# Layer 1 of a two-layer model: D times u as a TensorE product with a diagonal matrix, the gate's product on VectorE, and a new order of the middle batches

### Which function is being tuned?

```python
def _L1_attn_ref(x, W_in, conv_w, conv_b, W_x, W_dt, b_dt, A_log, D_param, W_out):
    xz = jnp.einsum('btm,im->bti', x, W_in)
    x_d, z = jnp.split(xz, 2, axis=-1)
    ...
    x_d = _silu(...)                       # u: 512 channels
    ...
    def step(h, inp):
        d_t, b_t, c_t, u_t = inp
        dA = jnp.exp(d_t[..., None] * A)
        h = dA * h + d_t[..., None] * b_t[:, None, :] * u_t[..., None]
        y = jnp.einsum('bds,bs->bd', h, c_t)
        return (h, y)
    ...
    y = jnp.moveaxis(ys, 0, 1) + D_param * x_d
    y = y * _silu(z)
    return jnp.einsum('btd,md->btm', y, W_out)
```

### What was edited?

The product D u is no longer part of VectorE's step. ScalarE builds four diagonal matrices `Dg` once, by scaling the identity with a column of D, and TensorE multiplies `Dg[:, k]` by u and adds it in PY, as the fifth product of the sum. VectorE's step is now the gate: it multiplies PY by silu(z) and writes G. GpSimd no longer has a step there. The next block's first fold waits for that gate, and the product D u on TensorE waits for the block's load of US. The two small tiles `es` and `rows` of the routing become parts of SelT, and `Dg` is a new tile. In the order table the steps of the middle batches (1 to 6) have new places; those of the first and the last batch move by a few places. From batch 2 to batch 5 the places repeat with a period of 635, before and after.

```diff
--- before.py
+++ after.py
@@ -1523,357 +1523,358 @@
 PROJECTIONS = [(kind, what, i) for kind in range(2) for what in ("qkv", "kqv")[kind] for i in range(4)]
...
-    "skip": [[373, 523, 661, 810], [986, 1124, 1291, 1457], [1621, 1759, 1926, 2092], [2256, 2394, 2561, 2727],
-        [2891, 3029, 3196, 3362], [3526, 3664, 3831, 3997], [4161, 4299, 4468, 4597], [4767, 4901, 5035, 5138]],
-    "gate": [[337, 540, 743, 828], [1035, 1159, 1324, 1464], [1670, 1794, 1959, 2099], [2305, 2429, 2594, 2734],
-        [2940, 3064, 3229, 3369], [3575, 3699, 3864, 4004], [4209, 4335, 4496, 4604], [4780, 4906, 5082, 5139]],
...
+    "skip": [[361, 502, 657, 784], [940, 1116, 1266, 1434], [1576, 1751, 1901, 2069], [2211, 2386, 2536, 2704],
+        [2846, 3021, 3171, 3339], [3481, 3656, 3806, 3974], [4116, 4295, 4441, 4595], [4754, 4890, 5021, 5136]],
+    "gate": [[371, 523, 665, 806], [965, 1152, 1294, 1442], [1597, 1787, 1929, 2077], [2232, 2422, 2564, 2712],
+        [2867, 3057, 3199, 3347], [3502, 3692, 3834, 3982], [4139, 4327, 4470, 4591], [4769, 4903, 5037, 5140]],
...
+    "diag": [[205]],
 }
...
@@ -1955,6 +1956,8 @@
         PR, PT = sb("PR", [2, T]), sb("PT", [4, T])
         Sel, SelT = sb("Sel", [NT, NQ]), sb("SelT", [NQT, T])
         RL = [XT, Sel[:].rearrange("p (a t) q -> p a (t q)", a=2)]
+        es, rows, part = SelT[:, 0], SelT[:, 1], sb("part", [2])
+        Dg = sb("Dg", [NB, P])
         KJ = Sel[:].rearrange("p (a t) q -> p a (t q)", a=2)
         KR, KC = sb("KR", [T]), sb("KC", [NT])
         XG = KR[:].rearrange("p (k q) -> p k q", k=ND)
@@ -1962,7 +1965,6 @@
         YR, X = sb("YR", [NQT, D]), sb("X1", [NT, D])
         ahead, ties = sb("ahead", [2, NT]), sb("ties", [NT])
         ssq, fx = sb("ssq1", [NT]), sb("fx", [NT])
-        es, rows, part = sb("es", [T]), sb("rows", [T]), sb("part", [2])
         first, kinv = sb("first", [1]), sb("kinv", [1])
         nmax, sums, rec = sb("nmax", [4, 4]), sb("sums", [TILES, AH]), sb("rec", [TILES, AH])
         RX = sb("RX", [AH, DH])
@@ -2251,10 +2253,6 @@
                     after(pool, "scan", b, n)
                     done(pool.tensor_tensor(h, h, bc, ALU.mult), "cg")
 
-                def gate(b, k):
-                    after(pool, "skip", b, k)
-                    done(pool.tensor_tensor(G[:, k], G[:, k], US[:, 1], ALU.mult), "gate")
-
                 def power(b):
                     after(pool, "fx", b, 0)
                     done(pool.tensor_tensor(fx[:], ssq[:], half[:], ALU.pow), "pow")
@@ -2284,8 +2282,6 @@
                         drive(b, i)
                     elif what == "cg":
                         times_c(b, i)
-                    elif what == "gate":
-                        gate(b, i)
                     elif what == "pow":
                         power(b)
                     elif what == "sel":
@@ -2435,10 +2431,17 @@
                     if g == 0:
                         pe.wait_ge(s["consts"], CONSTS)
                     if n % 4 == 0 and g:
-                        after(pe, "skip", *divmod(g // 4 - 1, NB))
+                        after(pe, "gate", *divmod(g // 4 - 1, NB))
                     for j in range(4):
-                        q = mm(PY[32 * j:32 * j + 32], fold[:], HB[:, (4 * g + j) % HR], n % 4 == 0, n % 4 == 3)
+                        q = mm(PY[32 * j:32 * j + 32], fold[:], HB[:, (4 * g + j) % HR], n % 4 == 0, False)
                     done(q, "fold")
+
+                def skip(b, k):
+
+                    after(pe, "fold", b, *range(4 * k, 4 * k + 4))
+                    after(pe, "diag", 0, 0)
+                    pe.wait_ge(over["us_in"], 16 * (NB * b + k + 1))
+                    done(mm(PY[:], Dg[:, k], US[:, 0], False, True), "skip")
 
                 def tail(b, t):
 
@@ -2479,6 +2482,8 @@
                         widen(b, i)
                     elif what == "fold":
                         fold_states(b, i)
+                    elif what == "skip":
+                        skip(b, i)
                     elif what == "tail":
                         tail(b, i)
 
@@ -2495,6 +2500,12 @@
                     loaded(act, 0, "small_in")
                     own.now(act.activation(A[:], A[:], ACT.Exp))
                     done(act.activation(A[:], A[:], ACT.Copy, scale=-1.0), "asc")
+
+                def diagonals():
+                    loaded(act, 0, "small_in")
+                    for k in range(NB):
+                        q = act.activation(Dg[:, k], ident[:], ACT.Copy, scale=Dp[:, k:k + 1])
+                    done(q, "diag")
 
                 def scale_weights(i):
                     kind, W = i // 3, (Wq, Wk, Wv)[i % 3][i // 3]
@@ -2637,6 +2648,8 @@
                         exponentials()
                     elif what == "asc":
                         rates()
+                    elif what == "diag":
+                        diagonals()
                     elif what == "gam":
                         scale_weights(i)
                     elif what == "ssq":
@@ -2789,16 +2802,14 @@
                     after(dve, "scan", b, n)
                     done(dve.tensor_tensor(HB[:, (NCH * b + n) % HR], PD[n % 2][:], bc, ALU.mult), "mult")
 
-                def skip(b, k):
-                    after(dve, "fold", b, *range(4 * k, 4 * k + 4))
-                    loaded(dve, b, "small_in")
-                    dve.wait_ge(over["us_in"], 16 * (NB * b + k + 1))
+                def gate(b, k):
+                    after(dve, "skip", b, k)
                     if b == 0:
                         dve.wait_ge(over["gate_dma"], 16)
                     if k == 0:
                         after(dve, "tail", b - 1, *range(NT))
-                    done(dve.scalar_tensor_tensor(out=G[:, k], in0=US[:, 0], scalar=Dp[:, k:k + 1], in1=PY[:],
-                                                  op0=ALU.mult, op1=ALU.add), "skip")
+                    done(dve.tensor_tensor(G[:, k], PY[:], US[:, 1], ALU.mult), "gate")
+
 
                 def largest(b, m):
                     after(dve, "score", b, m // 2)
@@ -2872,8 +2883,8 @@
                         scan(b, i)
                     elif what == "mult":
                         times_c(b, i)
-                    elif what == "skip":
-                        skip(b, i)
+                    elif what == "gate":
+                        gate(b, i)
                     elif what == "max":
                         largest(b, i)
                     elif what == "rec":
```

More of the change, by code:

```diff
@@ L1525 @@
 L1_ORDER = {
-    "dbu": [[6, 25, 30, 37, 15, 39, 60, 41, 82, 74, 69, 81, 90, 95, 196, 102, 191, 176, 217, 224, 257, 228, 250,
[55 rows of a table removed]
-    "scan": [[238, 256, 259, 262, 268, 267, 279, 284, 306, 301, 334, 308, 343, 341, 362, 348, 370, 358, 389, 387,
[27 rows of a table removed]
-    "mult": [[246, None, 261, None, 275, None, 299, None, 316, None, 335, None, 356, None, 364, None, 377, None,
[55 rows of a table removed]
-    "fold": [[288, 312, 345, 361, 400, 442, 489, 501, 542, 582, 614, 654, 699, 730, 773, 788], [836, 870, 919, 947,
[6 rows of a table removed]
-    "skip": [[373, 523, 661, 810], [986, 1124, 1291, 1457], [1621, 1759, 1926, 2092], [2256, 2394, 2561, 2727],
-        [2891, 3029, 3196, 3362], [3526, 3664, 3831, 3997], [4161, 4299, 4468, 4597], [4767, 4901, 5035, 5138]],
@@ L1675 @@
-    "gate": [[337, 540, 743, 828], [1035, 1159, 1324, 1464], [1670, 1794, 1959, 2099], [2305, 2429, 2594, 2734],
-        [2940, 3064, 3229, 3369], [3575, 3699, 3864, 4004], [4209, 4335, 4496, 4604], [4780, 4906, 5082, 5139]],
-    "us_ld": [[124, 517, 622, 765], [965, 1090, 1211, 1431], [1600, 1725, 1846, 2066], [2235, 2360, 2481, 2701],
-        [2870, 2995, 3116, 3336], [3505, 3630, 3751, 3971], [4138, 4265, 4387, 4588], [4715, 4859, 4964, 5096]],
-    "dd_ld": [[59, 68, 106, 78, 133, 108, 270, 209, 471, 447, 485, 509, 538, 592, 649, 612], [754, 752, 793, 759,
[6 rows of a table removed]
@@ L1686 @@
-    "bc_ld": [[46, 48, 113, 55], [658, 709, 831, 845], [1299, 1351, 1467, 1481], [1934, 1986, 2102, 2116], [2569,
-        2621, 2737, 2751], [3204, 3256, 3372, 3386], [3839, 3891, 4007, 4021], [4518, 4603, 4615, 4675]],
-    "h_load": [[], [355], [936], [1574], [2209], [2844], [3479], [4126]],
-    "xt": [[3, 4], [372, 376], [958, 964], [1593, 1599], [2228, 2234], [2863, 2869], [3498, 3504], [4148, 4129]],
-    "xta": [[11], [379], [973], [1608], [2243], [2878], [3513], [4152]],
-    "xtv": [[9], [384], [974], [1609], [2244], [2879], [3514], [4147]],
@@ L1692 @@
-    "ssq": [[0, 5, 7, 1], [399, 371, 396, 405], [989, 957, 978, 995], [1624, 1592, 1613, 1630], [2259, 2227, 2248,
-        2265], [2894, 2862, 2883, 2900], [3529, 3497, 3518, 3535], [4179, 4139, 4159, 4176]],
-    "fx": [[26], [430], [1018], [1653], [2288], [2923], [3558], [4182]],
-    "pow": [[2], [455], [1036], [1671], [2306], [2941], [3576], [4206]],
[4 rows of a table removed]
-    "cinit": [[23, 19, 51, 43], [422, 449, 465, 486], [1011, 1031, 1043, 1063], [1646, 1666, 1678, 1698], [2281,
```

(177 more changed lines are left out.)

### What did one profiled run look like?

The page is one execution under the profiler, slowest core; times in us unless marked ns, Lnnn a source line. Parts: engine busy times, 40 slices in busy tenths (PEclk is TensorE's granted clock), DMA queues, the critical chain, the costliest instruction groups (busy, mean ns, idle before and its releaser), DMA issues.

```text
span 1885.6 us, 44200 instructions
## 1 busy us (share of the span) xinstructions
PE 1668.8 (89%) x13508; PEld 998.6 (53%) x13508; DVE 1495.5 (79%) x2774; ACT 1379.4 (73%) x3284; POOL 1393.7 (74%) x1147
## 2 busy tenths in 40 slices
PE   5889889988884869789999989989989999999897
PEld 3566566675662335346446446446446445545555
DVE  4755766747645799889898899999889889888896
ACT  3667767867751776867877887887887887795774
POOL 2433834736806058899899899899899899798996
PEclk8899999999997889899999999999999999999899
DMA  9344464364545663363545436426426436345430
GB/s 292 99 135 114 114 191 102 118 188 97 145 153 124 166 174 90 111 171 90 141 135 129 123 110 172 119 94 169 117 76 177 136 83 163 107 125 140 118 79 23
DMA packets 160088, 245.77 MB, mean 130 GB/s; under 512 B 30672, under 2 KB 105040, under 8 KB 159856
## 3 DMA queue, kind: packets, MB, share of 16 engines
q1 hardware_dynamic: 147568, 226.15, 42.4%
q0 software_dynamic: 12288, 16.79, 4.4%
HBM read 169.39 MB, written 73.47 MB: 129 GB/s over the span
## 4 chain that ended last, share of the span: by engine, by line
PE 29%; POOL 10%; DMA 8%; issue 6%; ACT 6%; SPq 4%; DVE 4%; POOLq 0%; ACTq 0%; DVEq 0%
PE bank L2301 25%; POOL HB L2246 6%; SPq L2169 4%; POOL HB L2252 3%; DMA dd_scratch<-U 2%; PE bank L2391 2%; DMA X<-x_scratch 2%; DMA BC<-ssm_scratch 1%; ACT bank L2579 1%; DVE bank L2785 1%; POOL SD L2272 1%; DMA out<-X 1%; DVE HB L2785 1%; ACT PT L2509 1%; POOL U L2279 1%
## 5 line engine op out<-in xcount | busy, mean ns | idle before, releaser
L2246 POOL TENSOR_TENSOR HB<-DD,BC 128x512 f32<-128x512 f32 x512 | 643.6, 1282 | 125.4 <-PE bank L2301 62.9
L2579 ACT ACTIVATE bank<-DD,A 128x512 f32<-128x512 f32 x512 | 351.8, 691 | 131.3 <-DVE HB L2790 77.9
L2252 POOL TENSOR_TENSOR HB<-HB,BC 128x512 f32<-128x512 f32 x256 | 324.0, 1279 | 27.8 <-DVE HB L2785 27.8
L2785 DVE TENSOR_TENSOR_SCAN bank<-bank,HB 128x512 f32<-128x512 f32 x256 | 311.7, 1217 | 40.1 <-ACT bank L2579 25.6
L2785 DVE TENSOR_TENSOR_SCAN HB<-bank,HB 128x512 f32<-128x512 f32 x256 | 310.6, 1213 | 17.7 <-POOL HB L2246 15.6
L692 POOL DMA_INDIRECT X<-expert_out_scratch,slot x64 | 114.9, 1796 | 132.8 <-DMA expert_out_scratch<-YS 109.2
L2790 DVE TENSOR_TENSOR HB<-bank,BC 128x512 f32<-128x512 f32 x256 | 175.6, 686 | 14.6 <-DVE bank L2785 0.5
L2301 PE MATMUL bank<-HB,fold 128*32 128x512 f32 x1024 | 141.6, 625 | 31.4 <-POOL HB L2252 16.5
L2391 PEld LDWEIGHTS bank<-ident,PR 128*128 128x128 f32 x768 | 88.9, 144 | 88.5 <-issue 49.9
L2391 PE MATMUL bank<-ident,PR 128*128 128x128 f32 x768 | 116.5, 284 | 21.4 <-ACT PR L2610 9.1
L2301 PE MATMUL bank<-Ka,Qa 64*128 64x128 f32 (+1 forms) x768 | 110.9, 407 | 21.4 <-ACT PT L2509 16.0
(11 more groups left out here) (288 smaller groups left out, 3717.3 us busy)
## 6 DMA issues: line engine op xcount, KB each, us to landing
DD<-dd_scratch SPq DMA_DIRECT2D x512, 128.0 KB, 3.5
ROW<-row_scratch SPq DMA_DIRECT2D x64, 256.0 KB, 4.1
BC<-ssm_scratch SPq DMA_DIRECT2D x128, 128.0 KB, 4.9
US<-us_scratch SPq DMA_DIRECT2D x32, 512.0 KB, 5.0
XL<-sorted_scratch SPq DMA_DIRECT2D x92, 128.0 KB, 2.8
expert_out_scratch<-YS SPq DMA_DIRECT2D x92, 128.0 KB, 1.8
us_scratch<-U SPq DMA_DIRECT2D x8, 1024.0 KB, 4.2
us_scratch<-SD SPq DMA_DIRECT2D x7, 1024.0 KB, 6.7
```

Of the source, the lines that this page charges most:

```text
L2246: done(pool.tensor_tensor(HB[:, c % HR], du, bc, ALU.mult), "dbu")
L2252: done(pool.tensor_tensor(h, h, bc, ALU.mult), "cg")
L2579: done(act.activation(PD[n % 2][:], delta, ACT.Exp, scale=A[:, k:k + 1]), "dA")
L2785: done(dve.tensor_tensor_scan(h if n % 2 else dA, dA, h, 0.0, ALU.mult, ALU.add), "scan")
```

### What were the times without the change?

| | |
|---|---|
| time, median of 3 | 1874.66 us (1873.93 to 1876.09) |
| the profiled execution's own time | 1887.36 us |
| span of the profile | 1885.6 us |
| TensorE (PE) busy | 1668.8 us, 89% |
| VectorE (DVE) busy | 1495.5 us, 79% |
| ScalarE (ACT) busy | 1379.4 us, 73% |
| GpSimd (POOL) busy | 1393.7 us, 74% |
| mean granted clock of TensorE | 0.967 |

### Faster or slower?

The kernel now needs 3.3% more time.

The changed kernel took 1943.22 us, the kernel before 1881.15 us in the runs beside it (ten each). The ratio is 1.033 with a 95% interval of 1.030 to 1.036: slower by some 62 us. The forecast was 1871 us.

What follows compares the result with a forecast made beforehand. TensorE was taken as fullest engine, coupled with GpSimd and VectorE by the ring HB. A net 0.5 us a batch, 3 us, plus 0.4 us at the end made 3.4 us less: about 1871 us, between 1856 and 1890.

Steps and rivals of the forecast that it cites:

- TensorE is the fullest engine, and the product is more work on it: Middle batches: TensorE busy 144.2 and 142.6 of 150 us; four added products cost 3.8 us a batch, 30 us in eight.
- the prediction's own case for slower: TensorE keeps half or more of its idle time: 2 us a batch recovered against 3.8 added, 1889 us; slower had chance 0.37.
- GpSimd's 5.1 us a batch make its products earlier: Removing GpSimd's gate, 32 times 1.274 us, frees 5.1 us a batch, so its products come earlier and TensorE waits less.
- the 4.3 us of recovery a batch: Six middle batches: earlier GpSimd products and the new order recover about 4.3 us against 3.8 added, 0.5 us net a batch.
- The new order can place folds nearer to when they are ready: Middle batches: the new order can place folds nearer to readiness, sharing in the 4.3 us a batch recovered.
- The end of the kernel gets 0.4 us shorter: The sequence behind each batch's last fold gets 0.4 us shorter, which counts at the end of the kernel.

### Why was the prediction wrong?

**The main cause.** The kernel became 3.3% (62 us) slower, and the new order of the middle batches is the main cause: with the new order and the old operations it took 1949.9 us, 3.8% over the kernel before, while the new operations in the old order cost 1.0%. The largest single piece of the order that was found is one entry. The store of delta and delta u (which the chunks of the next batch load back as the tile DD) stands ahead of the next batch's first eight loads of BC, which holds B and C, in SyncE's queue. SyncE holds everything behind the store until GpSimd has made delta u, its step du; then eight BC loads and one of US are issued between the store and the loads of DD that the next batch's first chunks need. With that store moved behind the BC loads, and nothing else, the changed kernel took 1910.8 us, 32 us less, and a load of DD landed in 3.2 us and not 7.1.

**"TensorE is the fullest engine, and the product is more work on it": right, with the size near.** The prediction charged 3.8 us a batch, 30 us in eight, as the full price if idle time stayed. With the new operations in the old order TensorE was busy 4.0 us more a batch, and the batch grew by 1.5 us (148.3 to 149.8): 2.4 us of idle time were taken up, near the 2 us of the prediction's own case for slower. With 16 of the product's 512 columns the kernel took 1875.9 us and not 1899.0. Of these 23 us some 18.5 are the product, 2.3 us a batch; in the two profiled executions 6.4 us lie ahead of the first product.

**"GpSimd's 5.1 us a batch make its products earlier": true only in small part.** This was the first half of the step that failed, the 4.3 us of recovery a batch. With the gate off GpSimd and the product cut to 16 columns, a batch took 0.6 us less with 4.8 us less work on GpSimd, and the kernel 1875.9 us, ratio 0.998 (0.996 to 1.001). TensorE's waits for GpSimd's products with C fell from 4.1 to 2.0 us in three batches. GpSimd's wait for folds from 1000 to 1600 us grew from 30.1 to 46.8 us, 4.1 us a batch, so most of the relief became waiting. It was already in the profile: an engine that waits 44.0 us in 800 for ring slots to come free is mostly ahead of the one that frees them.

**"The new order can place folds nearer to when they are ready": wrong, and the larger miss.** The prediction took it that relief and order together recover 4.3 us of TensorE's idle time a batch. In the changed kernel that idle time rose by 4.7 us, from 6.6 to 11.3. The prediction read the order table only as a possible gain and never asked what new places could cost: that the order was new entered the sum as a gain, and the strongest opposite case only as a smaller gain, at 1889 us; both, and the range to 1890 us, lay under the measured 1943. The table could be read without a run: in the new one the store of batch 2 has the place 1319 and the first BC loads 1337 and 1410, in the old one the store has 1388 and these loads 1299 and 1351. A step on an in-order queue that waits long, put ahead of steps that could go at once, was there to be seen.

From 1000 to 1800 us SyncE stood 146.3 us in front of this store waiting for GpSimd's du, against 30.8 us before, and issued none of the BC loads behind it. The page "DMA: Bandwidth & Descriptors" of the Trainium skill states, in its section "Anatomy of one DMA — SWDGE (gpsimd) path", that a semaphore wait happens on the sequencer that issues the DMA, before it is dispatched, and that the DMA engines don't wait. The trace agrees as to where the wait happens.

**The sum itself had a slip.** It set the recovery of the six middle batches against the product's cost in those six and left out the product in the first and the last batch, 7.5 us by its own figure. With them its terms give about 1879 us and not 1871. Against the measured 1943 us that is small.

**"The end of the kernel gets 0.4 us shorter": not tested.** It is far below what these runs resolve.

**What stays open.** With the store moved, 1.6% (1.0 to 2.1) over the kernel before is left, and the product's 1.0% (0.7 to 1.3) would fit in it. The batches show more: from the store of batch 1 to that of batch 7 this kernel took 20.6 us more than the new operations in the old order, 3.4 us a batch, which the other new places cost. Which of them, was seen in waits and not isolated: GpSimd's products with C waited 33.8 us for scans from 1000 to 1600 us in that kernel, 8.8 us in the kernel before. Taking the old places for all of SyncE's steps made the changed kernel slower still, 1992.5 us, with that queue then blocked elsewhere: these places of SyncE's steps fit the old order of the other engines and not the new one.

### What carries over to other kernels?

When a change brings a new order, price it as a change of its own, and read in-order queues first: which entry waits longest, and what stands behind it that could have gone already. Before crediting relief of an engine, see what that engine waits for; if it waits for the engine that receives the work, as GpSimd did for TensorE's folds, little of the relief comes through. And run the parts apart, operations in the old order and order with the old operations: two kernels settled here what the split of busy and idle time got wrong. Compare the same batches too, and not only the whole: where the totals of two kernels lay 12 us apart, six batches lay 20.6 us apart.

### What did the runs show of the hardware?

- With nine more loads among them, the same 24 loads of 128 KB took 7.1 us to land (median) instead of 3.2; the 16 DMA engines were 89.9% busy over 35 us against 66.5%. The share of DMA over a whole period was 0.44 to 0.45 in both and showed nothing of it.
- In the kernel with the new order alone TensorE once stood idle for 3.33 us, waiting for VectorE, and the granted clock fell from 1.00 to 0.50, the lower of its two levels (1.2 and not 2.4 GHz), from 1338 to 1344 us. Eight records that take 1.89 us elsewhere took 3.78 us:

```profile
1338.35 3.78 PE L2351 MATMUL bank<-Wao,OT 128*128 128x256 f32 x8 [3.33 <-DVE OT L2877]
```

```profile
1340.00:1342.00 2.00, 2.00 (x5) 1.14 (x4) 1.76 (x3) 1.39 (x5) 1.13 (x1) 0.50 1.02 220
```

The two periods beside it have such a stretch too. In the changed kernel TensorE waited 1.90 us at that step of one batch, and the clock stayed at 1.00. A mean of 0.98 over a period hides the fall.
- TensorE's busy time in a period rose from 141.7 to 146.5 us with the same 809 matmul records, where only the order had changed. In three periods the products of that shape took 39.7 us and not 34.7, 5 of the 15 us. The Trainium skill says on its page "Perfetto Trace Analysis", under the per-engine timelines for the Tensor Engine instruction, that the profiler estimates a matmul's end from the instruction and doesn't observe it; whether any of the rest comes from that, no run here shows.
